# Layer 1's experts: up products with the copied weights as the stationary operand and the rows as the moving one

**Profile.** How to read it: one execution, slowest core, us unless ns; L and a number is a source line. 1 busy time by engine, 2 the same in 40 slices (tenths; PEclk the granted TensorE clock), 3 DMA queues, 4 the chain that set the end, 5 groups by cost and what they waited for, 6 DMA issues and landing times. The chain is left out here.

```text
span 3104.9 us, 58524 instructions
## 1 busy us (share of the span) xinstructions
PE 2567.7 (83%) x16150; PEld 1930.6 (62%) x16150; DVE 1943.9 (63%) x6247; ACT 1278.2 (41%) x2639; POOL 1731.6 (56%) x1909
## 2 busy tenths in 40 slices
PE   5877888888777189999999999946666989949998
PEld 5663444555444078789999998822223978846665
DVE  4766777887766225565788778855554545634554
ACT  1222555555555044344444444422224545522222
POOL 4770177777771177713777577778883007842332
PEclk9996888887887599999999999977778999979999
DMA  6875566677662687755666666533332332332221
GB/s 193 253 241 98 103 152 147 150 178 174 145 163 77 150 272 191 213 158 151 181 181 180 168 180 181 164 87 99 98 103 75 110 97 79 91 67 65 64 62 40
DMA packets 570982, 433.16 MB, mean 140 GB/s; under 512 B 118882, under 2 KB 530481, under 8 KB 569648
## 3 DMA queue, kind: packets, MB, share of 16 engines
q1 hardware_dynamic: 371992, 247.66, 30.9%
q0 software_dynamic: 51584, 101.15, 12.1%
q10 hardware_dynamic: 147096, 80.61, 9.2%
HBM read 235.12 MB, written 194.74 MB: 138 GB/s over the span
## 5 line engine op out<-in xcount | busy, mean ns | idle before, releaser
L1916 POOL DMA_INDIRECT weights_ring<-ys,ffn_pos x448 | 442.3, 987 | 261.8 <-issue 129.6
L597 POOL DMA_INDIRECT xs<-front_rows,front_rpos x448 | 434.4, 970 | 268.1 <-issue 135.7
L798 DVE TENSOR_REDUCE front_negmax<-front_psN 108x1 f32<-108x324 f32 x768 | 328.8, 485 | 154.8 <-PE front_psN L649 151.9
L1685 PE MATMUL exp_psH<-weights_experts,exp_xT 128*128 x1688 | 408.6, 386 | 5.6 <-DVE exp_hid L1852 4.2
L1685 PEld LDWEIGHTS exp_psH<-weights_experts,exp_xT 128*128 128x128 f32 x1688 | 309.2, 193 | 43.8 <-issue 9.5
L724 ACT ACTIVATE front_probs<-front_psS 108x972 f32<-108x972 f32 x256 | 250.7, 979 | 167.6 <-PE front_psS L627 162.4
L1852 DVE TENSOR_TENSOR exp_hid<-exp_hid,exp_psH 128x512 f32<-128x512 f32 x211 | 144.4, 685 | 228.6 <-ACT exp_hid L1737 222.3
L1903 POOL DMA_INDIRECT xs<-weights_ring,ffn_pos x208 | 202.2, 972 | 105.1 <-issue 66.2
L649 PE MATMUL front_psN<-front_k_stack,front_q_stack 96*108 96x324 bf16 x768 | 202.0, 366 | 67.5 <-DVE front_context L837 31.5
L2020 POOL DMA_INDIRECT mix_got<-ys,ffn_pos x208 | 203.3, 977 | 59.2 <-issue 56.4
L1701 PE MATMUL exp_psY<-weights_experts,exp_hidT 128*128 x1688 | 225.6, 277 | 2.4 <-DVE exp_hidT L1857 1.7
(11 more groups left out here) (293 smaller groups left out, 5503.8 us busy)
## 6 DMA issues: line engine op xcount, KB each, us to landing
exp_x<-xs SPq DMA_DIRECT2D x844, 64.0 KB
ys<-exp_y ACTq DMA_DIRECT2D x211, 256.0 KB
emb_patches<-in_patches SPq DMA_DIRECT2D x32, 588.0 KB, 6.2
front_q_stack<-q_scratch SPq DMA_DIRECT2D x192, 81.0 KB
front_k_stack<-k_scratch SPq DMA_DIRECT2D x192, 81.0 KB
weights_experts<-in_exp ACTq DMA_DIRECT2D x8, 1536.0 KB, 8.3
exp_x<-xs SPq DMA_DIRECT2D x92, 130.0 KB, 2.1
v_scratch<-emb_v SPq DMA_DIRECT2D x32, 324.0 KB
```

Source lines behind the costliest of these rows:

```text
L597: pool.indirect_dma_start(d["xs0"][tile.group], bass.IndirectOffsetOnAxis(ap=rpos[j][0:tile.rows, k:k + 1], axis=0), rows[j][0:tile.rows, ...
L798: nc.vector.tensor_reduce(negmax[score % 2][:, t, k:k + 1], psN[0:R, t, 0:TOK], AX.X, ALU.max, negate=True).then_inc(s_max, 1)
L1685: mm = nc.tensor.matmul(psH[a % 2][:, b // 2, (b % 2) * 2 * I:(b % 2 + 1) * 2 * I], xT[a % 2][:, b * 128:(b + 1) * 128], w[:, bass.ds(at[b ...
L1916: pool.indirect_dma_start(got[u % S][0:tile.rows, k, :], None, d["ys0"][t], bass.IndirectOffsetOnAxis(ap=r.pos[0:tile.rows, tile.n, k:k + ...
```

**Old kernel.**

- median of 3 runs: 3101.07 us (3096.81 to 3106.52)
- the profiled execution: its own time: 3106.65 us
- its span, mean granted TensorE clock: 3104.9 us, 0.891
- busy over the span: PE 83%, PEld 62%, DVE 63%, ACT 41%, POOL 56%
- experts of layer 1: first turn of rows, last: 2796.1 us, 3081.7 us
- VectorE there, mean of one: multiplication L1384, output L1396, destination L1394: 688, 342, 144 ns
- ScalarE there: copy of the turned rows L1369: 265 ns
- GpSimd there: scatter L1406: 971 ns

**Computes.**

```python
def _L1_ffn_ref(x, gate_w, w1, w2, w3, sw1, sw2):
    E = 8; K = 1; D = 128; I = 512
    xf = x.reshape(-1, D)
    logits = xf @ gate_w.T
    wts, idx = jax.lax.top_k(logits, K)
    wts = jax.nn.softmax(wts, axis=-1)
    comb = jnp.einsum('nke,nk->ne', jax.nn.one_hot(idx, E, dtype=xf.dtype), wts)
    h = jax.nn.silu(jnp.einsum('nd,eid->nei', xf, w1)) * jnp.einsum('nd,eid->nei', xf, w3)
    y = jnp.einsum('nei,edi->nd', h * comb[:, :, None], w2)
    y = y + jax.nn.gelu(xf @ sw1.T, approximate=False) @ sw2.T
    return y.reshape(x.shape)
```

**Patch.** The stage becomes one straight loop over the blocks. Ahead of a block's up products ScalarE copies the expert's gate weights and VectorE its up weights from `w` into tiles with a fixed place (`still`), two for each. The up products then hold a piece of 128 columns of those weights and let the turned rows pass, so that each piece of the inner layer comes out with its features in the partitions. The transposes of it, their PSUM tile and the copy behind them are gone, and so is one lag. ScalarE and VectorE now read the owner's number from the list themselves; TensorE reads it once per block, not twice. PSUM has two tiles for the down products. VectorE's order in a turn is weights, output of the older block, multiplication of the newer one. Loads of rows wait also for the destination's copy.

```diff
--- before.py
+++ after.py
@@ -1245,157 +1245,117 @@
 def experts(nc, g, d, f, r):
 
 
     U = 8
-    LOAD, TURN, UP, BACK, DOWN = 0, 2, 3, 4, 5
+    LOAD, TURN, UP, DOWN = 0, 2, 3, 4
     xs = d["xs" + str(f.layer)]
     out = d["out"].rearrange("b t e -> (b t) e")
-    I, C, G = f.I, f.C, f.G
-    N = f.blocks // G
+    I, C, E, N = f.I, f.C, f.E, f.blocks
     with Phase(nc, f"exp{f.layer}") as ph:
         w = r.w
         x = [ph.sb(f"x{j}", [128, WIDE]) for j in range(U)]
         to = [ph.sb(f"to{j}", [128, 1], I32) for j in range(U)]
-        xT = [ph.sb(f"xT{j}", [D, G * 128]) for j in range(2)]
-        hid = [ph.sb(f"hid{j}", [128, G * I]) for j in range(2)]
-        hidT = [ph.sb(f"hidT{j}", [128, G * I]) for j in range(2)]
+        xT = [ph.sb(f"xT{j}", [D, 128]) for j in range(2)]
+        still = [[ph.sb(f"still{k}_{j}", [D, I]) for j in range(2)] for k in range(2)]
+        hidT = [ph.sb(f"hidT{j}", [128, I]) for j in range(2)]
         y = [ph.sb(f"y{j}", [128, D]) for j in range(U)]
         psX = [ph.ps(f"psX{j}", [128, 512]) for j in range(2)]
         psH = [ph.ps(f"psH{j}", [128, 2, 512]) for j in range(2)]
-        psT = ph.ps("psT", [128, 512])
-        psY = ph.ps("psY", [128, 512])
+        psY = [ph.ps(f"psY{j}", [128, 512]) for j in range(2)]
         s_x = [ph.sem(f"x_in{j}") for j in range(U)]
         s_y_out = [ph.sem(f"y_out{j}") for j in range(U)]
         s_to = ph.sem("destination")
-        s_xturn, s_xT, s_up, s_silu, s_hid, s_hturn, s_hT, s_down, s_y = (ph.sem(n) for n in (
...
-            return base if isinstance(a.i, int) and a.i < U else base + a.i - U + 1
+        s_xturn, s_xT, s_gate_w, s_up_w, s_up, s_silu, s_hid, s_down, s_y = (ph.sem(n) for n in (
+            "x_turned", "xT_written", "gate_weights", "up_weights", "up", "silu", "hidden", "down", "y_written"))
+
+        def at_turn(n, lag):
+            a = n - lag
+            return a if 0 <= a < N else None
+
+        def owner(a, engine):
+
+            _, out = nc.values_load_multi_w_load_instructions(
+                r.list[0:1, a:a + 1], engines=[engine], min_val=0, max_val=E - 1,
+                skip_runtime_bounds_check_because="lists() clamps them to the last expert and counts from zero")
+            return out[0] * f.W
 
         with nc.Block() as block:
             @block.sync
             def _(sp):
-                def body(t, base, m, j):
...
-                each_group(sp, DOWN, body)
+                for a in range(N):
+                    wait(sp, s_y, a - U + 1)
+                    wait(sp, s_to, a - U + 1)
+                    _, at = nc.values_load_multi_w_load_instructions(
+                        r.list[0:1, N + a:N + a + 1], engines=[mybir.EngineType.SP], min_val=0, max_val=E * CAP1,
+                        skip_runtime_bounds_check_because="lists() clamps them to the block of pads")
+                    sp.dma_start(x[a % U][:], xs[bass.ds(at[0], 128), :]).then_inc(s_x[a % U], 16)
 
             @block.tensor
             def _(pe):
-                pe.wait_ge(r.s_w, 16 * B)
...
-                        for b in range(G):
+                for n in range(N + DOWN):
+                    a = at_turn(n, TURN)
+                    if a is not None:
+                        pe.wait_ge(s_x[a % U], 16 * (a // U + 1))
+                        wait(pe, s_xT, a - 1)
+                        nc.tensor.transpose(psX[a % 2][:, 0:128], x[a % U][:, 0:D], g.ident[:]).then_inc(s_xturn, 1)
+                    a = at_turn(n, UP)
+                    if a is not None:
+                        pe.wait_ge(s_xT, a + 1)
+                        wait(pe, s_hid, a - 1)
+                        for k, ready in enumerate((s_gate_w, s_up_w)):
+                            pe.wait_ge(ready, a + 1)
                             for c in range(C):
-                                mm = nc.tensor.matmul(psY[:, b * D:(b + 1) * D], hidT[n][:, (b * C + c) * 128:(b * C + c + 1) * 128],
-                                                      w[:, bass.ds(at[b] + 2 * I + c * D, D)], start=(c == 0), stop=(c == C - 1))
+                                mm = nc.tensor.matmul(psH[a % 2][:, k, c * 128:(c + 1) * 128], still[k][a % 2][:, c * 128:(c + 1) * 128], xT[a % 2][:],
+                                                      start=True, stop=True)
+                            mm.then_inc(s_up, 1)
+                    a = at_turn(n, DOWN)
+                    if a is not None:
+                        at = owner(a, mybir.EngineType.PE)
+                        pe.wait_ge(s_hid, a + 1)
+                        wait(pe, s_y, a - 1)
+                        for c in range(C):
+                            mm = nc.tensor.matmul(psY[a % 2][:, 0:D], hidT[a % 2][:, c * 128:(c + 1) * 128],
+                                                  w[:, bass.ds(at + 2 * I + c * D, D)], start=(c == 0), stop=(c == C - 1))
                         mm.then_inc(s_down, 1)
-                each_group(pe, DOWN, body)
 
             @block.scalar
             def _(act):
-                def body(t, base, m, j):
...
-                each_group(act, DOWN, body)
+                act.wait_ge(r.s_w, 16 * B)
+                for n in range(N + DOWN):
+                    a = at_turn(n, TURN)
+                    if a is not None:
+                        at = owner(a, mybir.EngineType.Activation)
+                        wait(act, s_up, 2 * (a - 1) - 1)
+                        nc.scalar.copy(still[0][a % 2][:], w[:, bass.ds(at, I)]).then_inc(s_gate_w, 1)
+                        act.wait_ge(s_xturn, a + 1)
+                        wait(act, s_up, 2 * (a - 1))
+                        nc.scalar.copy(xT[a % 2][:], psX[a % 2][:, 0:128]).then_inc(s_xT, 1)
+                    a = at_turn(n, UP)
+                    if a is not None:
+                        act.wait_ge(s_up, 2 * a + 2)
+                        wait(act, s_down, a - 1)
+                        nc.scalar.activation(hidT[a % 2][:], psH[a % 2][:, 0, :], ACT.Silu).then_inc(s_silu, 1)
 
             @block.vector
             def _(dve):
-                def body(t, base, m, j):
...
-                        nc.vector.scalar_tensor_tensor(y[a.j][:], psY[:, 0:D], x[a.j][:, 2 * D + 1:2 * D + 2], x[a.j][:, D:2 * D],
+                dve.wait_ge(r.s_w, 16 * B)
+                for n in range(N + DOWN):
+                    a = at_turn(n, TURN)
+                    if a is not None:
+                        at = owner(a, mybir.EngineType.DVE)
+                        wait(dve, s_up, 2 * (a - 1))
+                        nc.vector.tensor_copy(still[1][a % 2][:], w[:, bass.ds(at + I, I)]).then_inc(s_up_w, 1)
+                    a = at_turn(n, DOWN)
+                    if a is not None:
+                        dve.wait_ge(s_x[a % U], 16 * (a // U + 1))
+                        wait(dve, s_y_out[a % U], 16 * (a // U))
+                        nc.vector.tensor_copy(to[a % U][:], x[a % U][:, 2 * D:2 * D + 1]).then_inc(s_to, 1)
+                        dve.wait_ge(s_down, a + 1)
+                        nc.vector.scalar_tensor_tensor(y[a % U][:], psY[a % 2][:, 0:D], x[a % U][:, 2 * D + 1:2 * D + 2], x[a % U][:, D:2 * D],
                                                        ALU.mult, ALU.add).then_inc(s_y, 1)
-                each_group(dve, DOWN, body)
+                    a = at_turn(n, UP)
+                    if a is not None:
+                        dve.wait_ge(s_silu, a + 1)
+                        nc.vector.tensor_tensor(hidT[a % 2][:], hidT[a % 2][:], psH[a % 2][:, 1, :], ALU.mult).then_inc(s_hid, 1)
 
             @block.gpsimd
             def _(pool):
@@ -1406,7 +1366,7 @@
                     pool.indirect_dma_start(out, bass.IndirectOffsetOnAxis(ap=to[j][:], axis=0), y[j][:], None,
                                             bounds_check=NTOK - 1, oob_is_err=False).then_inc(s_y_out[j], 16)
                 for j in range(U):
-                    pool.wait_ge(s_y_out[j], 16 * visits[j])
+                    pool.wait_ge(s_y_out[j], 16 * len(range(j, N, U)))
 
 
 def ffn1(nc, g, d):
```

More of the change, by code:

```diff
@@ L1307, in _ @@
             @block.tensor
             def _(pe):
-                pe.wait_ge(r.s_w, 16 * B)
[L1311 to L1316, removed]
-                def body(t, base, m, j):
[L1319 to L1323, removed]
-                        for b in range(G):
[L1325 to L1355, removed]
-                            for c in range(C):
-                                mm = nc.tensor.matmul(psY[:, b * D:(b + 1) * D], hidT[n][:, (b * C + c) * 128:(b * C + c + 1) * 128],
-                                                      w[:, bass.ds(at[b] + 2 * I + c * D, D)], start=(c == 0), stop=(c == C - 1))
```

**Outcome.** The edit saved 1.3% of the run time.

| | before | after |
|---|---|---|
| median | 3102.75 us (3096.81 to 3106.52, 4 runs) | 3061.52 us (3060.5 to 3065.2, 4 runs) |
| the profiled execution: its own time | 3106.65 us | 3065.2 us |
| its span, mean granted TensorE clock | 3104.9 us, 0.891 | 3063.5 us, 0.893 |

The ratio is 0.987, with a 95% interval of 0.9855 to 0.9885: the kernel is 41.2 us faster.

What follows compares the result with a forecast made beforehand. TensorE was taken to bound the last stage: 0.89 + 0.11 + 1.78 = 2.78 us a block in place of 3.16, 0.38 us less, over 92 blocks 35 us. Forecast 3066 us, range 3058 to 3091 us.

Steps and rivals of the forecast that it cites:

- TensorE bounds the stage: Layer 1's 92 expert blocks, the last stage: TensorE busy all 100 us from 2900 to 3000 us, one block every 3.16 us.
- The transposes give back 0.44 us a block: Last stage, each block: removing the inner layer's four transposes takes 0.44 us off TensorE's 3.16 us period.
- Eight up products with their own weight loads cost 1.78 us in place of 1.72: Up products of each block: four down products of that form take 0.89 us, so eight take about 1.78 us.
- 92 blocks of 0.38 us give 35 us, fill and drain 1 to 2 us more: Whole last stage: period falls to 2.78 us, saving 35 us; one stage less to fill and drain may add 1 to 2.
- The time: Whole kernel: 3066 us forecast, range 3058 to 3091 us, chance of faster 0.85.
- The weight copies fit beside TensorE: Last stage, each block: VectorE stays near 1.9 us, ScalarE comes to about 1.5 us, both under the 2.78 us period.
- The rival that the loads of the owner's number into a register, on ScalarE and VectorE, make a loop of 3.3 us: Last stage: register loads before copies lengthen each block, giving about 3114 us; milder, 2.95 us and 3082 us; slower's chance 0.08.

**Why the prediction was right.**

The change took the four transposes of the inner layer that each block needed away from TensorE, which paces the last stage and waits for nobody in its steady part. This is the main cause of the gain, shown from both sides: put back alone into the changed kernel, with results that nobody reads, the transposes brought the time to 3106.6 us (1.0008 of the kernel before, interval 0.9993 to 1.0023); left out alone from the kernel before, they brought it to 3065.6 us (0.9862, interval 0.9834 to 0.989), as the change did with 3061.5 us (0.987, interval 0.9855 to 0.9885). Of the 41.4 us between the two profiled spans, 35.0 us arose in this stage.

- **TensorE bounds the stage.** Right. Between 2900 and 3000 us it was busy for 100 of 100 us before and after, at a granted clock of 1.00, and after the change ScalarE and VectorE spend 131.6 and 124.2 us of the 240 us from 2800 to 3040 us waiting for it. The period also follows work added to TensorE or taken from it, by the next point, which shows that TensorE sets the pace.
- **The transposes give back 0.44 us a block.** Right. The period is the time from one block to the next. Adding the four transposes to the changed kernel moved it from 2.79 to 3.22 us, taking them from the kernel before moved it from 3.16 to 2.72 us: 0.43 and 0.44 us.
- **Eight up products with their own weight loads cost 1.78 us in place of 1.72.** Right, 1.78 us. The estimate took the pace of the down products, which have the same form. A run with only 64 rows passing kept the same pace, so the weight loads or their pairing with a matmul carry it, not the rows. The Trainium skill, "TensorE: Matmul & The Clock Gate", section "LDWEIGHTS (loading the stationary operand)", puts the time of a load, in ns, at the number of held columns over 1.2; that makes an estimate of 107 ns for 128. The pace in the trace agrees, with 1.78 us over 16 loads, or 111 ns each, though a single load is recorded as 194 ns long. The old form passed 512 columns per load in 1.72 / 4 = 0.43 us, or 0.108 us per 128 columns. So the two forms lie close because the old one's pace per 128 passing columns is close to the new one's pace per load and matmul; why the two paces are so near was not tested.
- **92 blocks of 0.38 us give 35 us, fill and drain 1 to 2 us more.** Right to within 2 us. The stage became 35.0 us shorter in the profiled executions, from its first turn of rows to its last scatter. The steady period fell by 0.37 us, 34.0 us over 92 blocks, which leaves 1.0 us for the shorter fill and drain. The forecast of 3066 us took off the 35 us and left the 1 to 2 us out.
- **The time.** 3066 us was forecast and 3061.5 us measured, a gain of 41.2 us where the forecast had 35. The other 6.3 us of the difference of the two profiled spans were there before the stage began, in code that is the same in both. That the total gain beats the forecast is therefore not to the credit of the mechanism. The same code ahead of the stage does not take the same time in each execution. In the two kernels and the four variants of them that were run, each profiled once, the block list was loaded at 2779.9, 2780.2, 2780.3, 2783.5, 2786.5 and 2793.4 us, and all that lies ahead of this load is the same code. The first of these is the changed kernel and the fifth the kernel before. And 13 runs of the kernel before lie between 3098.17 and 3114.19 us. So this reads as scatter of the earlier stages and not as an effect of the change; that it is nothing else wasn't shown. The changed kernel's own four runs (3060.5 to 3065.2 us) may lie low: with the transposes added to it the median was 45.1 us higher, but the stage only 39.5 us longer.
- **The weight copies fit beside TensorE.** They do, but one term was too large: VectorE was given 684 ns for its weight copy, after the copy of the same shape that it loses, and took 421 ns. The 684 ns copy read PSUM and this one reads SBUF. When the transposes were left out of the kernel before, its copy read SBUF too, and took 420 ns. The Trainium skill, "VectorE: DVE Perf Modes", section "What auto-detection actually checks", says that an operation with a single source, with source and destination in SBUF and their outer sizes even or equal, takes a faster mode. The trace agrees, with the 421 against the 684 ns. VectorE thus works 0.35 + 0.68 + 0.42 + 0.15 = 1.6 us a block and not 1.9. ScalarE was given 597 ns for its copy and took 610 ns, and comes to 0.27 + 0.60 + 0.61 = 1.48 us, as forecast.
- **The rival that the loads of the owner's number into a register, on ScalarE and VectorE, make a loop of 3.3 us.** It did not come. A load takes 277 ns on ScalarE and 304 ns on VectorE (medians), once a block. Without the copies and the loads the period was 2.79 us, the same as with them, and the stage 262.1 against 262.6 us. In the steady part both engines wait for TensorE's results, and no wait of TensorE is recorded there.

**What to carry to other kernels.**

Where one engine is busy for the whole of a stage and the others wait for it, take the sum of that engine's starts over one period, take away what goes, and charge what comes at the pace of a group of the same form in the same trace. Where a product's result is transposed afterwards, look at turning the float32 product round, with weights held and rows passing. Here, with 128 rows passing per 128 columns held, it cost 0.06 us a block (1.78 in place of 1.72 us) and saved transposes of 0.44 us. The copies of the weights that came with it went to engines with room, a turn ahead. Before crediting a difference of spans to a stage, compare when the stage begins in both traces, and look whether the experiment's own preparation delays that start: four fills did, by about 3.5 us.

**What the runs showed of the hardware.**

- Halving the passing columns of a float32 matmul from 128 to 64 under a load of 128 held columns saved nothing: the pair stayed at 0.11 us (sixteen loads start over 2902.36 - 2900.57 = 1.79 us), and the period at 2.79 us.
- The recorded length of a weight load isn't its price: single loads are recorded with 194 ns (for transposes 141 to 145 ns), while loads follow each other every 0.11 us in both cases.
- A copy of 128x512 float32 took 421 ns on VectorE from SBUF and 684 ns from PSUM; on ScalarE, from SBUF, it took 610 ns, and the silu of the same size from PSUM 597 ns.
- A float32 product whose moving operand lies at an address from a register brings one register operation of 46 ns on TensorE's queue in the trace (368 for the 368 down products). These show in no longer pace: the down products' load and matmul take 0.90 / 8 = 0.11 us, and so do the up products' with fixed addresses, 1.78 / 16.
- Loading one number from SBUF into a register took 277 ns on ScalarE, 304 ns on VectorE and 332 ns on TensorE in the changed kernel (medians of 92 each), and TensorE stayed busy for 100 of 100 us beside them.
